# Layer one of a four-layer graph network: the loads of each block's records are issued by ACT instead of SyncE

### What does this kernel compute?

```python
edge_index = jnp.stack([src, dst])             # 53125 edges, 3125 nodes, sorted by dst
x = _layernorm(x + _L0_gnn_ref(x, edge_index, ...))                 # "layer one"
x = _layernorm(x + _L1_gnn_ref(x, edge_index, edge_attr_32, ...))
x = _layernorm(x + _L2_gnn_ref(x, src, dst, ...))
x = _layernorm(x + _L3_gnn_ref(x, src, dst, edge_type_3, edge_weight, ...))

def _L0_gnn_ref(x, edge_index, eps, W1, b1, g1, be1, W2, b2, g2, be2, bn_g, bn_be):
    for i in range(3):
        agg = jax.ops.segment_sum(x[src], dst, num_segments=3125)
        h = (1.0 + eps[i]) * x + agg
        h = jax.nn.relu(_bn(h @ W1[i] + b1[i], g1[i], be1[i]))
        h = jax.nn.relu(_bn(h @ W2[i] + b2[i], g2[i], be2[i]))
        x = _bn(h, bn_g[i], bn_be[i])
        if i < 2:
            x = jax.nn.relu(x)
    return x
```

### What does the change do?

The load of block `d` leaves SyncE's program. A new function `act_records` issues it on ACT's queue with the same waits, except for the one on `attr_packed`, which ACT raises itself; for block 0 it waits for `places_made` too. Block 0 is loaded ahead of the steps. For blocks 1 to 23 the call stands in the step of the block before, after ACT's copies of the adjacency and ahead of its two e1 halves. For block 24, the last, it stands after the two e1 halves of step 23. SyncE keeps its own waits on `filed`, and all its stores in the same order.

```diff
@@ sp_shadow
                     for c in range(max(0, last_chunk(d) - 1), last_chunk(d) + 1):
                         sp.wait_ge(sem(f"filed{c % 2}"), 16 * CHUNK * (c // 2 + 1))
-                    if d >= 2:
-                        sp.wait_ge(sem("ids_made"), d - 1)
-                        sp.wait_ge(sem("attr_packed"), d - 1)
-                    sp.dma_start(recd[d % 2], block_rows(d)).then_inc(sem(f"block_in{d % 2}"), 16)
                     filed = (last_chunk(d) + 1) * CHUNK * REC
@@
+        def act_records(act, d):
+
+            if d == 0:
+                act.wait_ge(sem("places_made"), 1)
+            for c in range(max(0, last_chunk(d) - 1), last_chunk(d) + 1):
+                act.wait_ge(sem(f"filed{c % 2}"), 16 * CHUNK * (c // 2 + 1))
+            if d >= 2:
+                act.wait_ge(sem("ids_made"), d - 1)
+            nc.scalar.dma_start(recd[d % 2], block_rows(d)).then_inc(sem(f"block_in{d % 2}"), 16)
+
         def act_shadow(act):
             for c in range(NCH):
                 act_high(act, -1, c, c)
                 act_mid(act, -1, c, c)
+            act_records(act, 0)
             for step in range(STEPS):
                 if step < NT:
                     d = step
@@
                         A(adj[d % 2][:, 4 * g:4 * g + m, :].rearrange("p s n -> p (s n)"), bank(4 + n % 2, m * SLOTS),
                           ACT.Copy).then_inc(sem("adj_made"), 1)
+                    if d < NT - 2:
+                        act_records(act, d + 1)
                     if d < NT - 1:
                         act_e1_half(act, d, 0)
                         act_e1_half(act, d, 1)
+                    if d == NT - 2:
+                        act_records(act, d + 1)
                 for l in range(3):
                     act_tail(act, l, step)
```

### What does the profiler show before the change?

One profiled execution on the slowest core, in us unless ns is written; L12 is line 12 of the kernel. 1 busy time (PEld: TensorE's weight loads), 2 busy tenths in 40 slices (PEclk: granted clock), 3 DMA queues, 4 the chain that ended last, 5 costly groups with the idle time before them and its releaser, 6 DMA issues.

```text
span 1695.4 us, 49722 instructions
## 1 busy us (share of the span) xinstructions
PE 1369.5 (81%) x20633; PEld 1258.5 (74%) x20634; DVE 1129.3 (67%) x3467; ACT 604.1 (36%) x1401; POOL 758.6 (45%) x806
## 2 busy tenths in 40 slices
PE   5766744757574889988999999699999977899994
PEld 4645633545463678978999999599889966899994
DVE  8756554645454654475555555689899876888886
ACT  0035533545453532123344444366666643000000
POOL 0777777777777500012444443000000003789984
PEclk7656766665666699998999999699999987999997
DMA  9338665756566755655877885666666412445542
GB/s 362 92 137 292 221 221 180 254 185 244 200 221 221 273 224 208 247 212 226 305 296 309 298 308 212 229 229 211 243 217 222 164 63 73 153 171 185 177 167 60
DMA packets 89281, 360.78 MB, mean 213 GB/s; under 512 B 24935, under 2 KB 38426, under 8 KB 82074
## 3 DMA queue, kind: packets, MB, share of 16 engines
q1 hardware_dynamic: 75739, 349.84, 56.6%
q0 software_dynamic: 13312, 7.69, 1.8%
HBM read 250.77 MB, written 106.68 MB: 211 GB/s over the span
## 4 chain that ended last, share of the span: by engine, by line
PE 43%; POOL 25%; DVE 14%; issue 9%; ACT 4%; DMA 2%; SPq 1%; POOLq 0%; DVEq 0%; ACTq 0%
POOL recs L2173 21%; PE ps L2900 9%; PE ps L2554 7%; PE ps L2888 7%; PE ps L3490 6%; PE ps L3155 4%; PE ps L3504 2%; POOL arena L3543 2%; POOL arena L3540 2%; PE ps L3140 2%; DMA recs<-arena 2%; DVE y L3313 2%; SPq L464 1%; DVE arena L3098 1%; DVE arena L3099 1%
## 5 line engine op out<-in xcount | busy, mean ns | idle before, releaser
L2173 POOL DMA_INDIRECT recs<-arena x416 | 413.0, 993 | 165.9 <-issue 125.6
L3540 POOL TENSOR_TENSOR arena<-arena 128x512 f32<-128x512 f32 x100 | 116.1, 1161 | 393.7 <-DVE arena L3613 393.7
L2958 POOL CAST arena<-arena 128x512 f32<-128x512 bf16 (+1 forms) x175 | 119.1, 683 | 347.8 <-DMA arena<-hot_out 174.3
L3490 PE MATMUL ps<-arena 125*128 125x64 bf16 x5850 | 190.1, 194 | 10.3 <-DVE arena L3565 5.2
L3490 PEld LDWEIGHTS ps<-arena 125*128 125x128 bf16 x5850 | 185.5, 98 | 10.6 <-DVE arena L3565 5.7
L3033 DVE TENSOR_TENSOR arena<-ps,arena 128x512 f32<-128x512 f32 (+1 forms) x175 | 114.1, 653 | 117.9 <-PE ps L2888 114.7
L2900 PE MATMUL ps<-arena 128*128 128x125 f32 x1300 | 182.2, 282 | 0.0
L2986 ACT ACTIVATE arena<-arena 128x512 f32<-128x512 f32 (+1 forms) x175 | 105.0, 601 | 171.1 <-DVE arena L3033 171.1
L2900 PEld LDWEIGHTS ps<-arena 128*128 128x128 f32 x1300 | 158.8, 192 | 0.0
L2301 DVE TENSOR_TENSOR arena<-arena 128x25 f32<-128x25 int32 x25 | 5.0, 198 | 213.4 <-DMA arena<-recs 184.3
L2554 PE MATMUL ps<-agg,arena 125*128 125x193 bf16 (+1 forms) x1250 | 146.0, 290 | 1.1 <-DVE yn L2572 1.1
(11 more groups left out here) (379 smaller groups left out, 2612.7 us busy)
## 6 DMA issues: line engine op xcount, KB each, us to landing
arena<-ids_out SPq DMA_DIRECT2D x100, 832.0 KB, 6.3
arena<-hot_out SPq DMA_DIRECT2D x75, 832.0 KB, 6.3
arena<-e_out SPq DMA_DIRECT2D x25, 1664.0 KB, 7.1
arena<-adj_out SPq DMA_DIRECT2D x41, 800.0 KB, 6.6
e_out<-arena SPq DMA_DIRECT2D x25, 1024.0 KB
hot_out<-arena SPq DMA_DIRECT2D x25, 832.0 KB
adj_out<-arena SPq DMA_DIRECT2D x25, 800.0 KB, 5.8
e_out<-arena SPq DMA_DIRECT2D x25, 640.0 KB
```

The source lines that it names most:

```text
L2173: nc.gpsimd.indirect_dma_start(out=recs, out_offset=bass.IndirectOffsetOnAxis(ap=slot_row[:, t:t + 1], axis=0), in_=rec_in[:, t, :], in_of ...
L2958: nc.gpsimd.tensor_copy(hot_e[s % NH][:, 0:len(js), :], hot_in[d % 2][:, js[0]:js[0] + len(js), :])\
L3490: ins = M(bank(step % 4, C, k * C), hot_r[d % 2][r][0:NP_, j * SLOTS:(j + 1) * SLOTS], px3[:, block_of(d, j), piece, r * C:(r + 1) * C], s ...
L3540: nc.gpsimd.tensor_tensor(x[:, 1, 0:m], x[:, 0, 0:m], hi(x[:, 0, :])[:, 0:m], ALU.subtract)\
```

### What were the times without the change?

| what | value |
|---|---|
| median of 3 runs | 1702.02 us (1700.04 to 1704.1) |
| profiled execution, its own time | 1698.35 us |
| span in the profile | 1695.4 us |
| granted TensorE clock, mean over the span | 0.839 of full speed |
| TensorE matmul busy | 1369.5 us (81%) |
| VectorE busy | 1129.3 us (67%) |
| ACT busy | 604.1 us (36%) |
| GpSimd busy | 758.6 us (45%) |
| chain that ended last | PE 43%, POOL 25% (L2173, the scatters, alone 21%), DVE 14%, issue 9%, ACT 4%, DMA 2% |
| L2173, scatters of records | 416, 993 ns each, last one starts at 582.3 us |
| L2225, loads of a block's records | 25, the first at 102.9, the last at 585.8 us |
| L2301, VectorE's first instruction of a block | idle 213.4 us before it, 184.3 of them until the load had landed |

### Did it help?

New time over old: 1.0042, so close to no change.

The changed kernel took 1708.63 us in the median of 15 runs (1704.68 to 1712.79), the kernel before 1701.13 us in 15 runs beside it (1697.04 to 1705.53). The ratio is 1.0042, with a 95% interval of 1.0031 to 1.0053, so the change is a loss of about 0.4%. The two medians lie 7.5 us apart.

What follows compares the result with a forecast made beforehand. The prediction took GpSimd's scatters to pace layer one, with TensorE's chain behind the last block. It added 7 us for the late last load and 1 us for contention to 1702.0, giving 1710.0 us, range 1705.0 to 1718.0.

Steps and rivals of the forecast that it cites:

- No gain was to be had from the move: Layer one's block loads: SyncE's queue waits 207.7 us for GpSimd's scatters, so issuing from ACT can't make records exist sooner.
- The late load: Last block's load, behind ACT's edge-product copies: issue moves from 585.8 to about 593.9, VectorE starts 8.1 us later, TensorE 7.
- catch-up: TensorE behind VectorE's tables in the last block: about 1 us of its present lag is caught up, leaving 7 us.
- Contention: Loads beside stores: a few tenths to 2 us per load, mostly hidden; the late load and few before add about 1.

Runs made afterwards that it cites:

- e1: Not a run: the edge product of a block in layer one, which ACT copies in two halves, each a group of copies.
- both edits: Changed kernel, with the last load put ahead of ACT's two halves of edge-product copies and SyncE's stores of every step held until the load has landed: 1703.02 us, ratio 1.0008.

### Why was the prediction right?

**The main cause.** The kernel became 7.5 us slower, where 8 us were forecast, because the load of the last block's records was issued behind both of ACT's e1 halves of the block before (its two groups of copies of the edge product): in the traces at 595.8 us instead of 585.8 us. With that load alone put ahead of the e1 halves, the kernel took 1701.17 us, the time of before (ratio 1.0, interval 0.9988 to 1.0012). With that load alone moved to the late place, and all others left on SyncE's queue, it took 1708.90 us, the time of the changed kernel. The last block has nothing behind it to hide the delay: the second round of layer one can't start until its adjacency and sums are there, and from there on TensorE is the busiest engine (of the 1073 us from 622 to 1695 us it is busy for 970 in the trace of before and 984 in that of the changed kernel).

**No gain was to be had from the move, right.** The prediction said that SyncE's load waits for GpSimd's scatters and not for SyncE's own stores (207.7 us of waits for the scatters' writes), so that another queue could not start it earlier. In the changed kernel the scatters take the same time, and only one block of 25 begins earlier than before, by 0.9 us. With every load on ACT's queue and the last one put ahead of the e1 halves, the kernel is as fast as before and no faster. What the prediction did not see is that the loads of blocks 2 to 5 would be issued 8 to 12 us late, behind ACT's own steps. The forecast had no term for this, and by luck it needed none: block 6 caught all of it up (221.12 us against 220.11), since its load waits for scatters in both kernels.

**The late load, right in kind and nearly in size.** The prediction took the issue to be the end of ACT's last e1 copy, 593.9 us, put VectorE's start 8.1 us later, let TensorE catch up 1 us, and came to 7 us. The runs isolate this term at 7.5 us (changed kernel against the one with the last load ahead) and about 8 us (last load alone late, against before), each to within about 3 us. The catch-up was read rightly. In the changed kernel the tables end at 610.68 (610.43 + 0.25), 11.0 us later than before, and TensorE's last products of the block at 611.91 (611.03 + 0.88), 9.9 us later. The kernel before, then the changed one:
```profile
601.23 0.83 PE L2386 MATMUL ps<-one,arena 128*128 128x1 bf16 x26
...
601.92 3.57 PE L2554 MATMUL ps<-agg,arena 125*128 125x193 bf16 x25
606.57 2.27 PE L2554 MATMUL ps<-agg,arena 125*128 125x193 bf16 x25 [1.07 <-DVE yn L2572]
...
609.10 1.81 PE L2554 MATMUL ps<-y,arena 125*128 125x192 bf16 x20
```
```profile
610.43 0.25 DVE L2345 TENSOR_SCALAR arena<-iota,arena 128x128 bf16<-128x128 bf16 x1
...
611.03 0.88 PE L2382 MATMUL ps<-one,arena 128*128 128x1 bf16 x26
...
612.09 4.20 PE L2565 MATMUL ps<-agg,arena 125*128 125x193 bf16 x25 [0.18 <-DVE yn L2583]
617.36 3.94 PE L2565 MATMUL ps<-agg,arena 125*128 125x193 bf16 x25 [1.07 <-DVE yn L2583]
...
621.56 1.81 PE L2565 MATMUL ps<-y,arena 125*128 125x192 bf16 x20
```
One step inside it was wrong, and that it did no harm is luck: a second error offset it. The load does not wait for the last e1 copy to end. It is issued at 595.81, 0.19 us after the first of the second half's four copies starts (595.62), while the last ends at 597.04. What holds it is the wait of that half for TensorE's product, not ACT's work. In the changed kernel this is 1.2 us earlier than the end of the copies, where the prediction put it; the load then took 5.5 us to VectorE's start instead of 4.53 us, which used most of it up.

**Contention, right in kind, its microsecond not shown.** The prediction expected each load to be slowed by a few tenths to 2 us by stores that now start beside it, mostly hidden, with about 1 us of it reaching the end. The slowing is there and larger: from issue to VectorE the median went from 4.0 to 6.0 us, and 12 of the 25 loads took more than 2 us above those 4.0 (6.6 to 8.7). The prediction named the stores only, and the worst loads are those with an 800 KB adjacency reload beside them: block 23 took 8.6 us instead of 4.2, and with the stores held back still 6.4. This agrees with the Trainium skill, page "DMA: Bandwidth & Descriptors", section "Issuing engines are not separate DMA queues", by which transfers that SyncE and ACT start run on the same 16 DMA engines and interleave.

What of it reaches the end is not to be told from nothing, and not from the forecast's 1 us either. With the last load early and the others still slowed (5.4 us) the time was that of before, to within 2 us either way. With the stores held back and the loads at 3.95 us the time did not fall: it stayed 0.43% above before, against 0.42% in the changed kernel. GpSimd's pace hides the slowing up to about block 22, where the next load waits for its scatters in any case. It does not hide it in block 23: in the trace with the last load early, block 24's load waits for ACT's adjacency copies, and the e1 product behind block 23 starts at 587.51 us instead of 585.57. Whether those 2 us are paid stays open.

**How a trace can mislead here.** The profiled execution of the changed kernel starts round two 12.5 us later than that of before (621.56 against 609.10), while the median lost 7.5 us. The difference of the traces comes apart as follows. 0.9 us is where the span begins. Block 23 is 2.8 us late: the e1 product behind it starts at 589.26 instead of 585.57, less that 0.9. From there to the next block sum (612.09 instead of 601.92) the late last load adds 6.5 us. The remaining 2.3 us lie in TensorE's two block sums, 4.20 and 3.94 us long instead of 3.57 and 2.27. In the changed kernel the granted clock is 0.50 of full speed, the lower of the two levels (1.2 GHz), from 605 to 620 us:
```profile
605.00:610.00 5.00, 2.44 (x16) 1.39 (x16) 5.00 (x32) 2.89 (x7) 0.00 (x0) 0.50 0.00 0
610.00:615.00 5.00, 4.41 (x51) 4.16 (x52) 2.64 (x17) 1.73 (x5) 0.00 (x0) 0.50 0.39 156
615.00:620.00 5.00, 3.93 (x25) 3.35 (x24) 1.18 (x4) 0.00 (x0) 0.00 (x0) 0.50 0.55 201
```
(the columns are busy time and instructions of PE, PEld, DVE, ACT and POOL, then the granted clock, the DMA share and GB/s). One could take this for a second cost of the idle TensorE in front of the late block. The other traces don't bear that out. With the last load early the second of these sums still took 3.93 us, at 0.50, and with the last load alone late it took 2.27 us:
```profile
608.53 3.93 PE L2563 MATMUL ps<-agg,arena 125*128 125x193 bf16 x25 [1.07 <-DVE yn L2581]
...
612.40 2.27 PE L2567 MATMUL ps<-agg,arena 125*128 125x193 bf16 x25 [1.07 <-DVE yn L2585]
```
Of the six kernels' traces three have 2.27 us here and three 3.93 to 3.96 us, and the two groups don't follow the place of the last load. Each kernel has one trace, so what sets the level here stays open, and a single trace can't assign it to the change.

### What carries over to other kernels?

Before a load is moved to another queue, ask what ends its wait: if it is the producer of the data, a free queue wins nothing, and the new queue's own waits (here a half of e1 that waits for TensorE) come in front of it. Look at the last iteration by itself: loads issued 8 to 12 us late in blocks 2 to 5 cost nothing, since the producer paces the blocks behind them, and the one late load in the last block cost the whole 7.5 us. When two traces differ by more than the medians do, take the place that differs and move it alone, in both directions: put it right in the changed kernel, and make it wrong in the kernel before.

### What did the hardware show that was not expected?

ACT's queue issued a DMA while ACT's own compute instructions that stand before it in the program, and wait for nothing further, had not run yet: at 595.81 with copies of the same half running until 597.04, and at 589.98 with copies until 591.22 in the kernel with the last load alone late. In both places the semaphore wait in front of those copies delayed the DMA, and the copies themselves did not.

The same load of 468 KB took between 3.3 and 8.7 us from its issue to VectorE's start in the changed kernel; with the stores held until it had landed, half of the blocks were begun within 3.95 us. What counts is not only what runs beside it but in which order it was issued: an 800 KB reload 0.4 us behind the load on the same queue left it at 3.5 to 4.3 us (seven blocks before), and the same reload at the same moment on the other queue, with the stores of that step held back, made it 6.1 to 6.9 us (the same seven blocks; 6.3 to 7.7 us in the kernel with both edits).
